# The first pair of the attention stage: its expert results loaded by SyncE, added by VectorE batch by batch, its masks behind its norms

## The chip, the cores and the metric

The kernel runs on one core of one Trainium2 chip. The metric is the device time of one execution in microseconds, as the median of several runs. The engines that the text names are TensorE (PE in the rows), VectorE (DVE), ScalarE (ACT), GpSimd (POOL) and SyncE (SP), which here only issues DMAs.

## The reference, cut to what matters

Sixteen batches of 512 tokens with 128 features go through four layers, each with a layer norm before it and a residual sum behind it: a message-passing layer over an adjacency, a mixture of experts, an attention layer over the same adjacency, and a second mixture of experts. The change lies where the second residual sum meets the third layer.

```python
x = x + gnn0(layernorm(x), adj)
x = x + ffn0(layernorm(x))       # two experts per token, each result times its weight
x = x + gnn1(layernorm(x), adj)  # attention
x = x + ffn1(layernorm(x))

def gnn1(h, adj):
    Wh = h @ W.T
    e = leaky_relu((Wh @ a1)[:, :, None] + (Wh @ a2)[:, None, :])
    e = where(adj == 0, NEG_BIG, e)
    return elu(softmax(e) @ Wh)
```

## The kernel before, in words

**Stages.** The first expert stage takes the tokens in groups of 512, each group to one expert. A group's results are scaled by VectorE (`result`, L1418) and written by GpSimd with indirect DMAs (`put_back`, L556) into `ys` in HBM: for each token two rows, copy 0 and copy 1, one for each of its two experts. The attention stage then works on eight pairs of batches, and the residual `x` of all tokens stays in SBUF (`xs`, 128 partitions, four tiles of 128x128 for a batch).

**The seam.** When all of `ys` has landed, GpSimd adds copy 0 and then copy 1 of each batch of a pair to `xs` by accumulating DMAs of 256 KB (`combine`, L525 to 537; copy 1 of a batch waits for its copy 0). VectorE takes mean and variance of the pair's eight tiles (`c_statistics`, `graph_statistics`: L1115, L1120, L1150), GpSimd raises the variance to the power -0.5 (`norm_power`, L510), VectorE makes the shift (`graph_shift`, L1154). ScalarE normalizes (`norm`, L600), TensorE transposes (`graph_t`, L815), ScalarE copies to SBUF (`graph_x`, L610), TensorE projects (`project_c`, L1015, and the row of scores, L1017), ScalarE copies the projection (`wh_part`, L715). The adjacency of a batch, 1 MB of integers, is loaded by SyncE (`load_adj`, L401, into one of two buffers, free once the mask of the batch two before is made) and turned into an additive mask by ScalarE (`mask`, L621). VectorE adds scores and mask with a row maximum (`c_sums`, L1447) and makes the biases of the exponentials (`c_bias`, L1460 to L1463).

**Then the loop.** `stream` runs `body_c` over the pairs. For each of eight blocks of 128 rows ScalarE takes two exponentials (`exps`, L742, L743), VectorE their maximum and row sum (`take_max`, L1469), TensorE transposes (L1043) and multiplies (L1053). Between the blocks stand the norm, masks and projection of the next pair, the statistics of the pair after that, and the routing of the pair before. Each engine's order of work is written out by hand, and every engine runs its list in order: an instruction that waits holds up all behind it.

**The order ahead of the loop, before.** SyncE: wait for all scatters, adjacency of batches 0 to 3, each as its buffer comes free. GpSimd: accumulations of pairs 0 and 1, the powers of both, then the loop. ScalarE: masks of batches 0 and 1, norm and transposed copies of both, the projection of batch 0. VectorE: statistics and shift of pair 0, then of pair 1 (whose tiles of statistics are one buffer with pair 0's, so it waits for the norm of pair 0), then the score sums and bias of batch 0. TensorE: transposes of both batches, projections of both. A second way to the power -0.5 exists in the kernel: `rsqrt` (L1127 to L1132), eleven dependent VectorE instructions, used in the first two stages.

The functions that the diff touches, and what calls them, with their line numbers:

Of the kernel before, what the change touches and what calls it, by code (L numbers as in the profile page):

```python
# [5 lines left out]
P = 128  # L6
NB, N, D = 16, 512, 128
T = N // P
# [68 lines left out]
def build(nc, x, adj, W1a, W2a, W1b, W2b, pack, pack2, b2rows, out):  # L77
    ctx = ExitStack()
    with ctx:
# [6 lines left out]
        def sems(prefix, names):  # L86
            return {n: sem(f"{prefix}_{n}") for n in names.split()}
# [24 lines left out]
        zt = sb("zt", [P, 16])  # L112
        cells = iter(range(15))

# [101 lines left out]
        C = sems("C", "adj0 adj1 k0 k1 y0 y1 conv u r nm xn tr xt proj wh sum bias e p rec ptr pt av fin mn ex add")  # L216
        R = [sems(f"R{l}", "u r xr hi rows t x lg mk d th pf pos sc0 sc1 cnt tiles cum row turned tab pad pad1 pad2 pad3 pad4") for l in range(2)]
        M = [sems(f"M{l}", "ld0 ld1 ld2 ld3 mt0 mt1 mt2 mt3 up gelu hi lo y yr sc0 sc1 sc2 sc3") for l in range(2)]
# [172 lines left out]
        def _(sp):  # L391
# [78 lines left out]
            def load_y(b, j):  # L470
                wait(sp, C["y1"], K * (b - 1))
                for k in range(K):
                    sp.dma_start(yb[j][:, k * N:(k + 1) * N],
                                 ys[bass.ds(b * N + k * TOK, N), :].rearrange("(p t) d -> p (t d)", t=T)
                                 ).then_inc(C[f"y{j}"], 16)

# [13 lines left out]
            scattered(0)  # L490

            load_adj(C, 0)
            load_adj(C, 1)
# [9 lines left out]
        def _(pool):  # L503
# [4 lines left out]
            def norm_power(i):  # L508
                pool.wait_ge(C["u"], i + 1)
                nc.gpsimd.tensor_tensor(rc[:, :], uc[:, :], mhalf[:, 0:TP], ALU.pow).then_inc(C["r"], 1)  # L510
# [18 lines left out]
            def combine(i, k):  # L529

                for j in range(2):
                    if k == 1:
                        pool.wait_ge(C[f"k{j}"], 16 * (i + 1))
                    b = 2 * i + j
                    nc.gpsimd.dma_start(xbatch(b), ys[bass.ds(b * N + k * TOK, N), :].rearrange("(p t) d -> p (t d)", t=T),
                                        accum_op=ALU.add).then_inc(C[f"{'ky'[k]}{j}"], 16)
# [27 lines left out]
            for k in range(4):  # L564
                pool.wait_ge(M[0][f"sc{k}"], 16 * (GS[0] // P) * len(range(k, NQS[0], 4)))
            for i in range(2):
                for k in range(K):
                    combine(i, k)
            norm_power(0)
            norm_power(1)  # L570
# [9 lines left out]
        def _(act):  # L580
# [7 lines left out]
            def norm(S, i, *parts):  # L588

                if S is A:  # L590
                    act.wait_ge(A["nm"], 1 + (min(i // 2, 2) if isinstance(i, int) else 2))
                    shift, scale, n0 = nA, rA, i * TP
                else:
                    wait_alone(act, (C["nm"], i + 1))
                    shift, scale, n0 = nm, rc, 0
                for j in parts:
                    wait(act, S["tr"], 2 * i + j - 1)
                    for t in range(T):
                        n = j * T + t
                        last = nc.scalar.activation(xn[j][:, t * D:(t + 1) * D], xtile(i * TP + n), ACT.Identity,  # L600
                                                    bias=shift[:, bass.ds(n0 + n, 1)], scale=scale[:, bass.ds(n0 + n, 1)])
                    last.then_inc(S["xn"], 1)
# [180 lines left out]

            for j in range(2):
                mask(C, j, j, 0)
            norm(C, 0, 0, 1)
            graph_x(C, 0, 0, 1)
            wh_part(0, 0)
            stream(act, body_c)
            experts(1)  # L790
# [4 lines left out]
        def _(pe):  # L795
# [261 lines left out]
            def body_c(i, o):  # L1057
                p = i - 1
                for q in range(2 * T):
# [19 lines left out]
                    if q == 7 and has(i + 1):  # L1079
                        project_c(2 * i + 3, 1)  # L1080

            graph_t(C, 0, 0)
            graph_t(C, 0, 1)
            project_c(0, 0)
            project_c(1, 1)
# [6 lines left out]
        def _(dve):  # L1092
# [59 lines left out]
            def graph_shift(i):  # L1152
                dve.wait_ge(C["r"], i + 1)
                nc.vector.scalar_tensor_tensor(col(nm[:, :]), v3(mvc[:, :], 2)[:, :, 0:1], -1.0, col(rc[:, :]),  # L1154
                                               ALU.mult, ALU.mult).then_inc(C["nm"], 1)
# [123 lines left out]
            def table(l):  # L1279
# [5 lines left out]
                nc.vector.tensor_tensor(tq[0:ne, 3:4], b[0:ne, 0:1], ecol[l][0:ne, :], ALU.add)  # L1285
                ch(nc.vector.tensor_scalar(nt[0][0:ne, :], b[0:ne, 0:P], float(g - 1), None, ALU.add))
                ch(nc.vector.tensor_scalar(nt[1][0:ne, :], nt[0][0:ne, :], g.bit_length() - 1, None, ALU.arith_shift_right))
# [150 lines left out]
            def c_statistics(i):  # L1438

                wait_alone(dve, (C["y0"], 16 * (i + 1)), (C["y1"], 16 * (i + 1)))  # L1440
                graph_statistics(i)

            def c_sums(b, j, t):
# [83 lines left out]

            c_statistics(0)
            graph_shift(0)
            dve.wait_ge(C["xn"], 2)  # L1530
            c_statistics(1)
            graph_shift(1)
            for t in range(T):
                c_sums(0, 0, t)
            c_bias(0, 0)
            stream(dve, body_c, ch, 40)
# [68 lines left out]
```

## Time and profile before

| | |
|---|---|
| median of 3 runs | 1060.6 us (1058.76 to 1065.66) |
| the profiled execution | 1059.97 us, its span 1058.3 us |
| busy share of the span | PE 73%, DVE 73%, ACT 55%, POOL 53% |
| mean granted TensorE clock | 0.853 of full speed |
| first expert stage ends (last matmul) | 490.6 us |
| first exponential of the attention stage | 540.07 us |

Times in the rows are microseconds from the span's start. In a row of the time order stand start, duration, engine, line, operation, tile written <- tiles read, shapes, count, and in brackets how long the engine was idle before it and what ended that. A clock of 1.00 is 2.4 GHz, 0.50 is 1.2 GHz.

### The profile page before, as it was taken

What the parts mean: (1) busy time and instruction counts of PE and PEld (TensorE: products, weight loads), DVE (VectorE), ACT (ScalarE), POOL (GpSimd) and SP (SyncE); (2) the same over time, 40 slices, a digit from 0 to 9 for tenths busy, and PEclk for the clock granted to TensorE, in tenths of its full rate; (3) what the DMA queues carried; (4) which work ended last, traced back from release to release, by engine and by line L of the source; (5) the groups of instructions that cost most, each with busy time, mean ns of one, the idle gap of its engine ahead of it and who ended that gap; (6) DMA issues with size and microseconds to landing.
All of it is one profiled execution on the core that took longest, in us unless ns stands there. A gap on an engine that the chain in (4) does not pass through costs nothing.

```text
span 1058.3 us, 25057 instructions
## 1 busy us (share of the span) xinstructions
PE 772.7 (73%) x6976; PEld 614.8 (58%) x6976; DVE 772.6 (73%) x2764; ACT 579.6 (55%) x1067; POOL 556.7 (53%) x526
## 2 busy tenths in 40 slices
PE   2366776646899999995066776767663488999996
PEld 1355665545477777774055666656563266777774
DVE  6788888874488888885046878787776266788885
ACT  3345555410466666662189988898971044455552
POOL 0006766776177777777312253354444445667666
PEclk9778778855899999998588888798985699999998
DMA  9913433114645544440834435353101577545442
GB/s 284 301 41 126 160 136 130 51 51 152 139 101 96 97 93 94 98 91 13 236 52 111 120 128 147 91 122 122 43 33 53 174 163 176 138 110 103 107 99 46
DMA packets 158656, 122.42 MB, mean 116 GB/s; under 512 B 105344, under 2 KB 121614, under 8 KB 158536
## 3 DMA queue, kind: packets, MB, share of 16 engines
q1 hardware_dynamic: 134920, 74.87, 27.8%
q0 software_dynamic: 21024, 41.07, 14.8%
q10 hardware_dynamic: 2592, 5.01, 1.4%
q8 instruction: 59, 0.97, 0.4%
q14 instruction: 61, 0.50, 0.2%
HBM read 61.23 MB, written 47.04 MB: 102 GB/s over the span
## 4 chain that ended last, share of the span: by engine, by line
PE 48%; DVE 20%; issue 13%; ACT 7%; POOL 6%; DMA 4%; DVEq 1%; SPq 1%; ACTq 0%; POOLq 0%
PE ps L938 7%; PE ps L953 6%; PE ps L952 6%; PE ps L934 6%; PE ps L954 6%; PE ps L935 6%; POOL slots L521 4%; PE ps L840 3%; PE ps L980 2%; DVE xr L1198 2%; ACT xn L600 2%; DMA xs<-ys 2%; PE ps L1053 2%; DVE stage L1447 2%; DVE st L1115 2%
## 5 line engine op out<-in xcount | busy, mean ns | idle before, releaser
L691 ACT ACTIVATE eb<-ps,cw 128x256 f32<-128x256 f32 (+1 forms) x392 | 205.6, 556 | 177.1 <-PE ps L938 168.3
L1409 DVE TENSOR_TENSOR adjF<-eb,adjI 128x512 f16<-128x512 f32 x274 | 191.7, 700 | 40.8 <-ACT adjI L695 32.7
L1408 DVE CAST adjI<-eb 128x512 f16<-128x512 f32 x235 | 110.3, 469 | 59.9 <-ACT eb L691 57.0
L521 POOL DMA_INDIRECT slots<-rows,posi x64 | 65.5, 1023 | 105.5 <-DVE posi L1273 87.2
L952 PE MATMUL ps<-wx,adjI 128*128 x624 | 112.5, 219 | 0.0
L954 PE MATMUL ps<-wx,adjF 128*128 x624 | 112.4, 219 | 0.0
L953 PE MATMUL ps<-wx,adjI 128*128 x624 | 112.4, 219 | 0.0
L556 POOL DMA_INDIRECT ys<-eb,idg x80 | 83.2, 1040 | 47.2 <-issue 26.4
L1043 PE MATMUL ps<-cw,stage 128*128 128x128 f32 x256 | 47.0, 312 | 73.1 <-DVE stage L1469 73.1
L556 POOL DMA_INDIRECT out_dram<-eb,adjI x60 | 66.5, 1109 | 50.2 <-DVE eb L1420 37.5
L556 POOL DMA_INDIRECT ys<-upd,idg x76 | 79.6, 1048 | 24.1 <-issue 24.1
L952 PE MATMUL ps<-wy,adjI 128*128 x472 | 88.4, 218 | 1.1 <-DVE eb L1420 0.5
L521 POOL DMA_INDIRECT slots<-wx,posi x64 | 68.5, 1071 | 35.5 <-DVE posi L1273 18.4
L954 PE MATMUL ps<-wy,adjF 128*128 x472 | 85.2, 219 | 0.0
L953 PE MATMUL ps<-wy,adjI 128*128 x472 | 85.1, 219 | 0.0
L1043 PEld LDWEIGHTS ps<-cw,stage 128*128 128x128 f32 x256 | 32.6, 158 | 87.7 <-DVE stage L1469 64.2
L521 POOL DMA_INDIRECT slots<-eb,posi x64 | 67.1, 1048 | 30.8 <-issue 20.2
L556 POOL DMA_INDIRECT out_dram<-upd,adjI x58 | 63.8, 1100 | 36.4 <-DVE upd L1420 25.4
L1053 PE MATMUL ps<-whE,stage 128*128 128x128 f32 x512 | 82.9, 315 | 0.0
L1053 PEld LDWEIGHTS ps<-whE,stage 128*128 128x128 f32 x512 | 76.4, 229 | 0.1
L874 PE MATMUL ps<-cw,xT 128*128 128x256 f32 x128 | 46.2, 524 | 41.2 <-DVE hl L1338 39.5
L1469 DVE SCALAR_TENSOR_TENSOR stage<-stage 128x512 f32<-128x512 f32 x64 | 44.0, 688 | 40.3 <-ACT stage L743 37.3
(215 smaller groups left out, 2340.4 us busy)
## 6 DMA issues: line engine op xcount, KB each, us to landing
adjI<-in_adj_dram SPq DMA_DIRECT2D x32, 1024.0 KB, 5.6
xs<-ys POOLq DMA_DIRECT2D x32, 256.0 KB, 4.4
adjI<-slots SPq DMA_DIRECT2D x59, 130.0 KB
slots<-padr ACTq DMA_DIRECT2D x18, 272.0 KB, 3.2
stage<-in_L_ffn_W_dram SPq DMA_DIRECT2D x3, 1024.0 KB, 9.5
slots<-padr SPq DMA_DIRECT2D x9, 288.0 KB, 2.5
slots<-padr POOLq DMA_DIRECT2D x6, 272.0 KB, 4.1
rows<-slots SPq DMA_TRANSPOSE x98, 3.6
```

The source lines that it names most:

```text
L521: nc.gpsimd.indirect_dma_start(slots[l], bass.IndirectOffsetOnAxis(ap=posi[w][:, c:c + 1], axis=0), held(l, w)[:, c * ROWS[l]:(c + 1) * RO ...
L556: nc.gpsimd.indirect_dma_start((ys, out.rearrange("b n d -> (b n) d"))[l], bass.IndirectOffsetOnAxis(ap=idg[l][k][:, WIDE[l] * h:WIDE[l] * ...
L691: last = nc.scalar.activation(place(l, hbuf(q), c), place(l, bank(q), c), ACT.Gelu, bias=bias, scale=1.0 / WS)
L934: nc.tensor.matmul(o, wh, xg[k4][:, 0:g], start=True, stop=False)
L938: last = nc.tensor.matmul(o, wl, xg[k4][:, 0:g], start=False, stop=True)
L952: nc.tensor.matmul(o, hhi[k][:, at:at + P], weight(l, e, own, 1, 0), start=(m == 0 and own == 0 and h == 0), stop=False)
L953: nc.tensor.matmul(o, hhi[k][:, at:at + P], weight(l, e, own, 1, 1), start=False, stop=False)
L954: last = nc.tensor.matmul(o, hlo[k][:, at:at + P], weight(l, e, own, 1, 0), start=False, stop=(c == 3 and h == g // P - 1))
L1043: last = nc.tensor.transpose(turned(q)[:, c * P:(c + 1) * P], part(2, q % T)[:, c * P:(c + 1) * P], idf[:, :])
L1053: last = nc.tensor.matmul(av(t), part(3, t)[:, c * P:(c + 1) * P], whE[j][:, c * (D + 1):c * (D + 1) + D], start=(c == 0), stop=(c == T - 1))
L1408: ch(nc.vector.tensor_copy(hi, hbuf(q)))
L1409: nc.vector.tensor_tensor(lo, hbuf(q), hi, ALU.subtract).then_inc(S["lo"], 1)
```

## The change

For pair 0 alone SyncE loads both copies of each batch into two buffers that the expert stage has left free (`yb`), ahead of the adjacency. VectorE adds them to `xs` batch by batch, makes the statistics of that batch and its power -0.5 with `rsqrt`, all in one chain (`c_first`), so that ScalarE can normalize batch 0 while VectorE works on batch 1. GpSimd accumulates pair 1 alone, and its power follows VectorE's statistics of pair 1, which now stand behind the score sums and bias of batch 0. ScalarE does for each batch norm, transposed copy, then mask; it names an exponential first, so that its table is loaded there. TensorE runs 16 matmuls on a bank that nobody reads, after the loads of batch 0, and projects batch 0 before it transposes batch 1. In `table` a maximum with 1 goes into an instruction that was there.

```diff
             def load_y(b, j):
-                wait(sp, C["y1"], K * (b - 1))
                 for k in range(K):
                     sp.dma_start(yb[j][:, k * N:(k + 1) * N],
                                  ys[bass.ds(b * N + k * TOK, N), :].rearrange("(p t) d -> p (t d)", t=T)
-                                 ).then_inc(C[f"y{j}"], 16)
+                                 ).then_inc(R[0][f"read{j}"], 16)
...
             scattered(0)
 
+            for j in range(2):
+                load_y(j, j)
             load_adj(C, 0)
             load_adj(C, 1)
...
-            for i in range(2):
-                for k in range(K):
-                    combine(i, k)
-            norm_power(0)
+            for k in range(K):
+                combine(1, k)
             norm_power(1)
             stream(pool, body_c)
...
-                    wait_alone(act, (C["nm"], i + 1))
+                    wait_alone(act, (R[0]["half"], 1) if isinstance(i, int) and i == 0 and parts == (0,) else (C["nm"], i + 1))
...
-            for j in range(2):
-                mask(C, j, j, 0)
-            norm(C, 0, 0, 1)
-            graph_x(C, 0, 0, 1)
+            nc.scalar.activation(zt[:, 14:15], off[:, 0:1], ACT.Exp)
+            norm(C, 0, 0)
+            graph_x(C, 0, 0)
+            mask(C, 0, 0, 0)
+            norm(C, 0, 1)
             wh_part(0, 0)
+            graph_x(C, 0, 1)
+            mask(C, 1, 1, 0)
             stream(act, body_c)
...
+            pe.wait_ge(R[0]["read0"], 16 * K)
+            pe.wait_ge(M[0]["yr"], NQS[0])
+            for _ in range(16):
+                nc.tensor.matmul(bank(7), low[:, P:2 * P], wx[0][:, 0:N], start=True, stop=True)
             graph_t(C, 0, 0)
+            project_c(0, 0)
             graph_t(C, 0, 1)
-            project_c(0, 0)
             project_c(1, 1)
             stream(pe, body_c)
...
-                ch(nc.vector.tensor_scalar(nt[0][0:ne, :], b[0:ne, 0:P], float(g - 1), None, ALU.add))
+                ch(nc.vector.tensor_scalar(nt[0][0:ne, :], b[0:ne, 0:P], 1.0, float(g - 1), ALU.max, ALU.add))
...
+            def c_first(j):
+
+                dve.wait_ge(R[0][f"read{j}"], 16 * K)
+                for k in range(K):
+                    ch(nc.vector.tensor_tensor(xbatch(j), xbatch(j), yb[j][:, k * N:(k + 1) * N], ALU.add))
+                lo, hi = j * T, (j + 1) * T
+                ch(sums_of(0, range(lo, hi)))
+                for t in range(lo, hi):
+                    last = nc.vector.bn_aggr(mvc[:, 2 * t:2 * t + 2], st6[:, 6 * t:6 * t + 6])
+                ch(last)
+                var = v3(mvc[:, 2 * lo:2 * hi], 2)
+                ch(nc.vector.tensor_scalar(col(uc[:, lo:hi]), var[:, :, 1:2], EPS, None, ALU.add))
+                rsqrt(rc[:, lo:hi], uc[:, lo:hi], T)
+                nc.vector.scalar_tensor_tensor(col(nm[:, lo:hi]), var[:, :, 0:1], -1.0, col(rc[:, lo:hi]), ALU.mult, ALU.mult
+                                               ).then_inc((R[0]["half"], C["nm"])[j], 1)
...
-            c_statistics(0)
-            graph_shift(0)
+            for j in range(2):
+                c_first(j)
+            for t in range(T):
+                c_sums(0, 0, t)
+            c_bias(0, 0)
             dve.wait_ge(C["xn"], 2)
             c_statistics(1)
             graph_shift(1)
-            for t in range(T):
-                c_sums(0, 0, t)
-            c_bias(0, 0)
             stream(dve, body_c, ch, 40)
```

The counts that GpSimd and VectorE wait for in the loop (`C["u"]`, `C["r"]`, `C["k.."]`, `C["y.."]`) are one lower for each pair, since pair 0 no longer adds to them.

## Rows read from the trace of the kernel before

**Rows 1.** Time order of SyncE from 500 to 560 us.

```profile
505.35 52.79 SPq L401 DMA_DIRECT2D adjI<-in_adj_dram  x6
```

**Rows 2.** Time order of GpSimd around the seam.

```profile
505.94 1.86 POOL L535 DMA_DIRECT2D xs<-ys  x2 [1.87 <-DMA ys<-upd,idg]
514.81 0.86 POOL L535 DMA_DIRECT2D xs<-ys  x1 [7.00 <-DMA xs<-ys]
...
526.83 2.00 POOL L510 TENSOR_TENSOR rc<-uc,mhalf 128x8 f32<-128x8 f32 x1
```

**Rows 3.** Time order of ScalarE from the first mask to the third.

```profile
517.45 2.00 ACT L621 ACTIVATE adjF<-adjI,off 128x2048 bf16<-128x2048 int32 x1 [4.16 <-DMA adjI<-in_adj_dram]
529.12 3.18 ACT L600 ACTIVATE xn<-xs,nm,rc 128x128 f32<-128x128 f32 x8 [9.68 <-DVE nm L1154]
...
537.33 1.28 ACT L742 ACT_TABLE_LOAD   x1
540.07 0.72 ACT L742 ACTIVATE stage<-stage,rowb 128x512 f32<-128x512 f32 x1 [1.45 <-DVE rowb L1463]
...
541.31 1.63 ACT L600 ACTIVATE xn<-xs,nm,rc 128x128 f32<-128x128 f32 x4
...
550.98 2.02 ACT L621 ACTIVATE adjF<-adjI,off 128x2048 bf16<-128x2048 int32 x1
```

**Rows 4.** The chain of waits at the seam: start us, us, what.

```profile
517.93 7.96 DMA xs<-ys
```

**Rows 5.** DMA issues at 505.35, 505.94, 513.32, 553.18: size, us to landing.

```profile
adjI<-in_adj_dram SPq DMA_DIRECT2D x1, 1024.0 KB, 5.9
xs<-ys POOLq DMA_DIRECT2D x1, 256.0 KB, 8.6
adjI<-in_adj_dram SPq DMA_DIRECT2D x1, 1024.0 KB, 8.0
adjI<-in_adj_dram SPq DMA_DIRECT2D x1, 1024.0 KB, 5.1
```

**Rows 6.** Time order of VectorE from the wait to pair 2's statistics.

```profile
522.73 1.65 DVE L1115 BATCH_NORM_STATS2 st<-xs 128x6 f32<-128x128 f32 x8 [31.22 <-DMA xs<-ys]
...
532.34 1.65 DVE L1115 BATCH_NORM_STATS2 st<-xs 128x6 f32<-128x128 f32 x8 [3.31 <-ACT xn L600]
...
536.69 0.17 DVE L1154 SCALAR_TENSOR_TENSOR nm<-mvc,rc 128x8 f32<-128x8 f32 x1 [1.75 <-POOL rc L510]
...
539.88 0.15 DVE L1463 SCALAR_TENSOR_TENSOR rowb<-ps,rowb 128x4 f32<-128x4 f32 x1
...
562.57 1.64 DVE L1115 BATCH_NORM_STATS2 st<-xs 128x6 f32<-128x128 f32 x8
```

**Rows 7.** Busy time by stretch: engines, granted clock, DMA share, GB/s.

```profile
506.00:509.00 3.00, 0.00 (x0) 0.00 (x0) 0.00 (x0) 0.00 (x0) 1.81 (x2) 0.50 0.74 215
540.00:560.00 20.00, 13.12 (x84) 10.69 (x85) 9.09 (x35) 19.80 (x36) 1.72 (x2) 0.92 0.44 103
660.00:680.00 20.00, 15.79 (x91) 13.88 (x91) 15.33 (x84) 18.48 (x36) 8.14 (x8) 0.67 0.41 75
```

**Rows 8.** Time order of VectorE: an add, and two dependent root steps.

```profile
33.66 0.69 DVE L1354 SCALAR_TENSOR_TENSOR xs<-upd,xs 128x512 f32<-128x512 f32 x1
...
61.35 0.17 DVE L1127 TENSOR_SCALAR tN<-ur 128x16 int32<-128x16 int32 x1
61.56 0.17 DVE L1128 TENSOR_SCALAR rr<-tN 128x16 int32<-128x16 int32 x1
```

**Rows 9.** Time order of TensorE: 24 bank-filling matmuls; the seam.

```profile
264.99 7.84 PE L964 MATMUL ps<-wx,cw 128*128 128x512 f16 x24 [0.37 <-DVE cw L1394]
...
530.83 1.12 PE L815 MATMUL ps<-cw,xn 128*128 128x128 f32 x4 [40.04 <-ACT xn L600]
...
533.27 1.94 PE L1015 MATMUL ps<-wC,xT 128*128 128x130 f32 x8
535.00 1.68 PE L1017 MATMUL ps<-xT,wS 128*128 128x512 f32 x2
```

More of the change, by code:

```diff
@@ L112, in build @@
         zt = sb("zt", [P, 16])
-        cells = iter(range(15))
+        cells = iter(range(12))
         stage = sb("stage", [P, 8192])
@@ L216, in build @@
         C = sems("C", "adj0 adj1 k0 k1 y0 y1 conv u r nm xn tr xt proj wh sum bias e p rec ptr pt av fin mn ex add")
-        R = [sems(f"R{l}", "u r xr hi rows t x lg mk d th pf pos sc0 sc1 cnt tiles cum row turned tab pad pad1 pad2 pad3 pad4") for l in range(2)]
+        R = [sems(f"R{l}", "u r xr hi rows t x lg mk d th pf pos sc0 sc1 cnt tiles cum row turned tab pad " + ("read0 read1 half", "pad1 pad2 pad3 pad4")[l])
+             for l in range(2)]
         M = [sems(f"M{l}", "ld0 ld1 ld2 ld3 mt0 mt1 mt2 mt3 up gelu hi lo y yr sc0 sc1 sc2 sc3") for l in range(2)]
@@ L508, in norm_power @@
             def norm_power(i):
-                pool.wait_ge(C["u"], i + 1)
+                pool.wait_ge(C["u"], i)
                 nc.gpsimd.tensor_tensor(rc[:, :], uc[:, :], mhalf[:, 0:TP], ALU.pow).then_inc(C["r"], 1)
@@ L532, in combine @@
                     if k == 1:
-                        pool.wait_ge(C[f"k{j}"], 16 * (i + 1))
+                        pool.wait_ge(C[f"k{j}"], 16 * i)
                     b = 2 * i + j
@@ L1152, in graph_shift @@
             def graph_shift(i):
-                dve.wait_ge(C["r"], i + 1)
+                dve.wait_ge(C["r"], i)
                 nc.vector.scalar_tensor_tensor(col(nm[:, :]), v3(mvc[:, :], 2)[:, :, 0:1], -1.0, col(rc[:, :]),
@@ L1438, in c_statistics @@
             def c_statistics(i):
-                wait_alone(dve, (C["y0"], 16 * (i + 1)), (C["y1"], 16 * (i + 1)))
+                wait_alone(dve, (C["y0"], 16 * i), (C["y1"], 16 * i))
                 graph_statistics(i)
+            def c_first(j):
[12 more added lines that the diff above has]
+                                               ).then_inc((R[0]["half"], C["nm"])[j], 1)
             def c_sums(b, j, t):
```

## The prediction, as put on record

> **What bounds the kernel now.** I read the chain of waits first, then the time order of each engine around the stretch in which it crosses a DMA, then what DMAs carried there. The stretch is the seam between the first expert stage and the attention stage. The last row of `ys` lands at about 505.3 us: SyncE's next load goes out then [rows 1], and GpSimd's first accumulating DMA at 505.94 [rows 2]. From there to the first exponential at 540.07 [rows 3] no engine is full; the chain runs through accumulating DMAs (one piece of 7.96 us, [rows 4]).
>
> Before, pair 0 goes: GpSimd issues copy 0 of both batches at 505.94; only when batch 0's has landed, 8.6 us later [rows 5], can copy 1 be issued, at 514.81 [rows 2]. VectorE waits 31.22 us and starts its statistics at 522.73 [rows 6], 17.4 us after 505.35. Its result is ready some 2.6 us later (as pair 1's below), at 525.3, but GpSimd takes up the power only at 526.83, for 2.00 us, behind issues for pair 1 [rows 2]. ScalarE's norm starts at 529.12 [rows 3]. After it VectorE does pair 1's statistics (532.34), waits for a second power until 536.69, and then the score sums and bias of batch 0, which end at 539.88 + 0.15 = 540.03 [rows 6]. ScalarE's exponentials start 0.04 later, and at 541.31 the norm of pair 1 [rows 3]. That norm is my mark: from there ScalarE is busy 19.80 of 20 us [rows 7], so what moves the mark moves the pairs behind it.
>
> **The change part by part.**
>
> *Loads of pair 0.* SyncE issues four loads of 256 KB (two copies, two batches) ahead of the adjacency, so they are the first 1 MB on its queue. Four more issues delay the adjacency's by some 1.6 us; it would wait behind those bytes anyhow. Landing: the first 1 MB on that queue, with the same two accumulating DMAs beside it, took 5.9 us now; alone 1 MB took 5.1 [rows 5]. So batch 1's rows are there by about 505.35 + 5.9 = 511.3, and batch 0's, the first half, between 508.3 (half of the 5.9, as if nothing in it were fixed) and 511.3. From 506 to 509 the engines moved 215 GB/s for 3 us, 645 KB [rows 7], over the 512 KB that are wanted, nearly all of it SyncE's; I take 509.2.
>
> That takes the loads to be first in their queue, which is read from the adjacency's row. The Trainium skill, page "DMA: Bandwidth & Descriptors", section "Issuing engines are not separate DMA queues", says that DMAs of every issuing engine run on the same 16 engines and interleave, so that issuing elsewhere saves only issue time; by it nothing is won by issuing from SyncE, and with landings at the accumulating DMAs' pace the sum would be 1052.1, the first rival below.
>
> *First part on VectorE (c_first), twice.* Two dependent adds of 128x512 at 0.69 + 0.04 (the gap is 0.21 from start to start of dependent 0.17 us instructions, less that [rows 8]): 1.46. Four statistics, half of 1.65, and a gap: 0.93. Four aggregates 0.36, EPS 0.21, eleven steps of the Newton root at 0.21 [rows 8]: 2.31, the shift 0.17. Sum 5.44. All dependent, all on the path: batch 0 ends at 509.25 + 5.45 = 514.7, batch 1 at 520.15. The work lies where VectorE was idle for 31.22 us, and replaces pair 0's statistics, power (2.00) and its place in GpSimd's queue.
>
> *Norms before masks on ScalarE.* Norm of batch 0: 514.8 to 516.4 (1.63 for four tiles [rows 3]). Transposes: four took 1.12 us at half clock [rows 9]; half of that at full. The copy of 128x512: an exponential of that size took 0.72 [rows 3]. So 517.7. Mask 0 then needs its adjacency, now the second MB on the queue: the second MB landed at 517.45 [rows 3]. So mask 0 runs 517.7 to 519.7 and hides the landing by a hair; if it lands late, it delays all behind it one for one. Norm of batch 1 520.2 to 521.9, whE 522.6, xT 523.3, mask 1 to 525.3. Its adjacency is the third MB; now the third was issued at 513.3 and took 8.0 [rows 5], so 521.3: hidden behind 523.3. First two exponentials 525.3 to 526.7.
>
> *VectorE behind it.* Score sums and bias took 540.03 - 536.86 = 3.17 [rows 6]. They start at 520.2 (c_first, mask 0 and the projection all end near there) and end at 523.4. Then pair 1's statistics: 534.94 - 532.34 = 2.60; the power and its hand-over 1.75; the shift 0.17 [rows 6]: 527.9. They need GpSimd's accumulation for pair 1. It is now the first on its queue, where pair 0's was, so it should land as that did, by 522.7 (VectorE's start [rows 6]), under 523.4: hidden by 0.7 us. VectorE's first maximum stands behind this wait for the power, and so does ScalarE's norm of pair 1, which is needed by the transposes of pair 1; the norm starts at 528.1. Against 541.31 that is **13.2 us earlier**; the maxima move by a like amount.
>
> *TensorE.* Its 16 added matmuls stand behind batch 0's loads and ahead of graph_t. 24 such took 7.84 us with the clock rising in them [rows 9]; 16 take two thirds of that, 5.2, at that mean, and less than the 7.84 in any case: from 509.2 to 514.4, at most 517.0, when the norm ends at 516.4. They cost nothing, at most 0.6 us on the way to mask 0. What they may bring: at half clock project_c of two batches took 533.27 to 536.68, 3.4 us [rows 9], so batch 0's alone, now before the transposes of batch 1, 1.7 to 3.4. I take it as over before 520.2; at worst the sums start 1.5 us later.
>
> *With one answer.* The Exp table (1.28 us) was loaded while ScalarE waited for the bias [rows 3]; ahead of the norms it lies in a wait as long: nothing either way, and if uncovered 1.3. Adjacency of pair 1 is issued after the masks, at 519.7 and 525.3 instead of 513.3 and (behind the mask that begins at 517.45) 519.5; 8.0 us [rows 5] gives 527.7 for batch 2, needed at 550.98 - 13.2 = 537.8 [rows 3]. GpSimd's accumulation for pair 2 goes out behind the second power, at about 528, wanted by statistics that ran at 562.57 [rows 6], now 549: 21 us for two accumulations in sequence, 17.2 at the 8.6 of the crowded one, hidden. The `max` in table() adds no instruction and no wait: 0.
>
> *Sum.* Profiled execution 1059.97 (span 1058.3 plus 1.7 around it) - 13.2 = **1046.8**. That execution stands 0.6 under the median of the runs, 1060.6. Bounds: rows at 508.3 give 14.1 saved, 1045.9; at 511.3 give 11.1, 1048.9; a cold projection takes 1.5 more, 1050.4. Where mask 1 is the limit (exponentials end at 526.7 and nothing waits for the power), 14.6 saved: 1045.4.
>
> **The rivals.**
>
> *Landings at the accumulating pace.* The four loads share engines with pair 1's accumulation and the adjacency. For: from 505.9 on GpSimd's 256 KB took 8.6 us [rows 5]. Against: 1 MB on SyncE's queue took 5.9 in that very window. Price: batch 0 at 514.5 instead of 509.2, 5.3 later: 7.9 saved, **1052.1**. It is what the rule named above would make of it. Here too belongs pair 1's accumulation landing some 5 us after 523.4.
>
> *The gain is given back.* The pairs behind settle on something that didn't move: GpSimd's queue, the adjacency, the stage's end. Against: the stage's loads are issued by masks and powers of the pairs before, so they move with it. **1058 to 1061.**
>
> *Slower: TensorE's clock.* Granted clock in the attention stage wanders, 0.92 in one stretch, 0.67 in another, with TensorE busy 13 to 16 of 20 us [rows 7]. A different phase at the start (matmuls, then gaps) could leave it at 1.2 GHz through the first pairs. Then 13.12 us of work at 0.92 become 24.1 at 0.5 in 20 us: TensorE is the bound and each 20 us become 24. The gain is gone after 3.3 such stretches; after six, 6 x 4.1 - 13.2 = 11.4 lost: **1071**. Against: ScalarE, busy 18 us or more in both stretches, sets the pace and gives TensorE the same pattern of work.
>
> *It doesn't do what it says:* pair 0's rows read before the last scatter would save more; the loads stand behind the wait for all scatters, so no.
>
> **How the numbers follow.** Forecast 0.78 (own range 1044 to 1050.4), slow landings 0.10 (1050 to 1054), given back 0.08, slower 0.04, the last one none. The time is the first case's: 1046.8. The range takes all of it and half of the second, with 1 us below the best bound for what the chain may shed besides: 1044 to 1053. A change within 1% (10.6 us, between 1050 and 1071.2) can't be told from none here; so faster 0.78 (the first case; its edge above 1050 and what of the second lies below it cancel), same 0.18 (the second and the third), slower 0.04.
>
> **What would show it.** Right: adds of 128x512 on VectorE from about 509, two chains of 5.4 us, the norm of batch 0 at 514.8, mask 0 at 517.7 waiting for nothing, the norm of pair 1 at 528.1, and every later pair 13 us earlier with the same length between. Wrong: first add after 512; mask 0 waiting for its adjacency; VectorE waiting for the accumulation of pair 1 past 523.4; the power taken late; the distance from the norm of pair 1 to the end grown by more than 3 us; a clock at 0.5 for 60 us behind the seam.

## The result, and the profile after

The changed kernel takes 1053.4 us (median of 19 executions, 1046.5 to 1060.3) against 1065.66 for the kernel before (median of 19, 1058.8 to 1068.5): a ratio of 0.9893 [0.9874, 0.9911], or 11.4 us less (9.5 to 13.4). The forecast was faster, at 1046.8 us, with a range that ended at 1053: the sign was right and 13.2 us of saving lie within the interval, but the absolute time was 6.6 us short and lies 0.4 above the range.

The profiled execution took 1051.35 us, with a span of 1049.8 (before 1059.97 and 1058.3). Its page, in busy us, share of the span and instructions, shows almost the same work in a shorter span:

```profile
PE 783.7 (75%) x6992; PEld 621.9 (59%) x6992; DVE 779.9 (74%) x2792; ACT 580.6 (55%) x1068; POOL 549.9 (52%) x521
```

The seam in time order, SyncE and GpSimd first (start us, us, instruction, idle time before it and what ended it). The four loads of `ys` go out from 505.27, ahead of the adjacency; GpSimd now issues pair 1's accumulations where pair 0's were [rows 2], and takes pair 1's power at once:

```profile
505.27 1.78 SPq L473 DMA_DIRECT2D eb<-ys  x4
...
505.87 1.86 POOL L537 DMA_DIRECT2D xs<-ys  x2 [1.89 <-DMA ys<-upd,idg]
...
507.09 18.19 SPq L402 DMA_DIRECT2D adjI<-in_adj_dram  x4
...
525.72 1.67 POOL L512 TENSOR_TENSOR rc<-uc,mhalf 128x8 f32<-128x8 f32 x1 [8.97 <-DVE uc L1157]
```

VectorE of the same stretch. Its wait for a DMA is 17.73 us where it was 31.22 [rows 6]; two chains of 5.3 us follow, then the score sums, then pair 1's statistics, with no wait over 0.2 us but that for the power:

```profile
509.14 1.42 DVE L1454 TENSOR_TENSOR xs<-xs,eb 128x512 f32<-128x512 f32 x2 [17.73 <-DMA eb<-ys]
...
514.29 0.16 DVE L1463 SCALAR_TENSOR_TENSOR nm<-mvc,rc 128x4 f32<-128x4 f32 x1
...
514.60 1.42 DVE L1454 TENSOR_TENSOR xs<-xs,eb 128x512 f32<-128x512 f32 x2
...
519.91 0.69 DVE L1470 CUSTOM_DVE_ANT_0 stage<-ps,adjF 128x512 f32<-128x512 f32 x1
...
523.04 1.65 DVE L1122 BATCH_NORM_STATS2 st<-xs 128x6 f32<-128x128 f32 x8
...
527.43 0.17 DVE L1161 SCALAR_TENSOR_TENSOR nm<-mvc,rc 128x8 f32<-128x8 f32 x1 [1.79 <-POOL rc L512]
```

ScalarE, with the mark of the prediction, the norm of pair 1, in the last row: 527.68 where it was 541.31 [rows 3]:

```profile
514.55 1.65 ACT L600 ACTIVATE xn<-xs,nm,rc 128x128 f32<-128x128 f32 x4 [25.02 <-DVE nm L1463]
...
517.50 2.00 ACT L621 ACTIVATE adjF<-adjI,off 128x2048 bf16<-128x2048 int32 x1
...
520.01 1.65 ACT L600 ACTIVATE xn<-xs,nm,rc 128x128 f32<-128x128 f32 x4 [0.50 <-DVE nm L1463]
...
522.89 1.99 ACT L621 ACTIVATE adjF<-adjI,off 128x2048 bf16<-128x2048 int32 x1
...
524.79 0.71 ACT L742 ACTIVATE stage<-stage,rowb 128x512 f32<-128x512 f32 x1
...
527.68 1.65 ACT L600 ACTIVATE xn<-xs,nm,rc 128x128 f32<-128x128 f32 x4 [1.57 <-issue]
```

And TensorE, with the 16 added matmuls ahead of the first transposes and batch 0's projection; the transposes took 1.12 us before [rows 9]:

```profile
509.16 5.35 PE L1088 MATMUL ps<-wx,cw 128*128 128x512 f16 x16 [18.48 <-DMA eb<-ys]
516.25 0.66 PE L818 MATMUL ps<-cw,xn 128*128 128x128 f32 x4 [1.74 <-ACT xn L600]
517.60 1.16 PE L1018 MATMUL ps<-wC,xT 128*128 128x130 f32 x8 [0.69 <-ACT xT L610]
```

So in this pair of traces the norm of pair 1 comes 13.6 us earlier. The norms of pairs 2 to 7 come 13.5, 13.5, 13.4, 13.4, 13.4 and 12.8 us earlier, the bank-filling matmuls that open the second expert stage 9.6, the end 8.5. These matmuls, before and after:

```profile
829.28 7.31 PE L964 MATMUL ps<-wy,cw 128*128 128x512 f16 x24 [0.91 <-DVE tab L1312]
819.65 7.14 PE L967 MATMUL ps<-wy,cw 128*128 128x512 f16 x24 [0.91 <-DVE tab L1319]
```

The gain is made where it was forecast; in this pair of traces 5 us of it are lost behind the mark, most from the last pair's norm on. Whether that belongs to the change was the first thing to settle.

### The profile page after: what moved, and what is told of

It reads as the page before. It is cut to its first block, busy times and chain, and to the rows that moved or that the text cites. A ratio compares the mean times of both kernels' runs of the same rounds, so it can differ in the third digit from the quotient of the medians.

```text
span 1049.8 us, 25119 instructions
## 1 busy us (share of the span) xinstructions
PE 783.7 (75%) x6992; PEld 621.9 (59%) x6992; DVE 779.9 (74%) x2792; ACT 580.6 (55%) x1068; POOL 549.9 (52%) x521
## 3 DMA queue, kind: packets, MB, share of 16 engines
q0 software_dynamic: 20448, 40.02, 14.1%
## 4 chain that ended last, share of the span: by engine, by line
PE 42%; DVE 14%; issue 10%; ACT 6%; POOL 5%; DMA 4%; SPq 3%; DVEq 0%; POOLq 0%; ACTq 0%
PE ps L941 6%; PE ps L956 5%; PE ps L955 5%; PE ps L937 5%; PE ps L957 5%; PE ps L938 5%; POOL slots L523 4%; PE ps L1056 2%; PE ps L983 2%; PE ps L843 2%; DVE stage L1470 1%; DMA rows<-slots 1%; DVE xr L1205 1%; PE ps L1046 1%; DVE ix L1239 1%
## 5 line engine op out<-in xcount | busy, mean ns | idle before, releaser
L523 POOL DMA_INDIRECT slots<-rows,posi x64 | 66.2, 1035 | 109.0 <-DVE posi L1280 90.7
L1046 PE MATMUL ps<-cw,stage 128*128 128x128 f32 x256 | 49.3, 324 | 72.4 <-DVE stage L1492 72.4
L1056 PE MATMUL ps<-whE,stage 128*128 128x128 f32 x512 | 86.3, 325 | 0.0
L558 POOL DMA_INDIRECT out_dram<-upd,adjI x58 | 64.6, 1114 | 33.0 <-DVE upd L1427 22.3
L1056 PEld LDWEIGHTS ps<-whE,stage 128*128 128x128 f32 x512 | 79.9, 238 | 0.0
## 6 DMA issues: line engine op xcount, KB each, us to landing
slots<-padr SPq DMA_DIRECT2D x9, 288.0 KB, 2.4
```

Of the source, the lines that this page charges most:

```text
L523: nc.gpsimd.indirect_dma_start(slots[l], bass.IndirectOffsetOnAxis(ap=posi[w][:, c:c + 1], axis=0), held(l, w)[:, c * ROWS[l]:(c + 1) * RO ...
L558: nc.gpsimd.indirect_dma_start((ys, out.rearrange("b n d -> (b n) d"))[l], bass.IndirectOffsetOnAxis(ap=idg[l][k][:, WIDE[l] * h:WIDE[l] * ...
L1046: last = nc.tensor.transpose(turned(q)[:, c * P:(c + 1) * P], part(2, q % T)[:, c * P:(c + 1) * P], idf[:, :])
L1056: last = nc.tensor.matmul(av(t), part(3, t)[:, c * P:(c + 1) * P], whE[j][:, c * (D + 1):c * (D + 1) + D], start=(c == 0), stop=(c == T - 1))
```

## Experiments

The stage lengths below are read from each kernel's trace. "Seam" runs from SyncE's first issue behind the last scatter to the norm of pair 1, "attention" from there to the bank-filling matmuls of the second expert stage; the last column is the time in that stretch at the lower clock (1.2 GHz), in us. The ratio is to the kernel before, timed beside it; a trace is one execution, the ratio rests on many.

| kernel | seam | attention | ratio | at 1.2 GHz |
|---|---|---|---|---|
| before | 36.0 | 288.0 | 1 | 103.7 |
| e1, before again | 36.8 | 289.8 | 1 | 91.9 |
| after | 22.4 | 292.0 | 0.9893 [0.9874, 0.9911] | 119.0 |
| e5, after again | 22.3 | 288.6 | 0.9856 [0.9837, 0.9876] | 95.1 |
| e6, 4 fillers | 21.8 | 293.4 | 0.9922 [0.9902, 0.9942] | 75.0 |
| e7, 8 fillers | 22.9 | 298.5 | 0.9939 [0.9917, 0.9961] | 54.4 |
| e2, no fill | 25.2 | 292.6 | 0.9880 [0.9842, 0.9917] | 111.7 |
| e3, loads late | 31.7 | 288.5 | 0.9960 [0.9935, 0.9986] | 90.8 |
| e4, masks first | 34.5 | 290.5 | 0.9963 [0.9937, 0.9990] | 113.0 |
| e8, statistics first | 26.3 | 290.2 | 0.9883 [0.9854, 0.9911] | 90.7 |
| e9, whole pair | 30.0 | 287.5 | 0.9940 [0.9909, 0.9971] | 96.4 |
| e10, GpSimd's adds | 30.3 | 291.6 | 0.9900 [0.9871, 0.9930] | 95.6 |
| e11, two queues | 24.0 | 293.9 | 0.9869 [0.9813, 0.9925] | 122.3 |

### Is part of the gain given back?

**Both kernels again, unchanged** (no edit).

> The kernel before, unchanged, profiled once more. The changed kernel's trace shows the norm of pair 1 at 527.7 us against 541.3, 13.6 us earlier, still 13.4 earlier at the sixth pair, and 9.6 earlier where the second expert stage starts. Theory 1 (the seam's gain is whole, and between 730 and 780 us the profiled execution of before had a better granted clock than is usual for it, 0.96 to 1.00 where the changed kernel had 0.56 to 0.84): this second execution of before lies near the median of many runs, 1065, and is longer than the first one behind the seam or in an expert stage, not at the seam: norm of pair 1 again at 541.3 within 0.5, and the way from there to the start of the second expert stage 288 us in the first one, now 290 to 294. Theory 2 (the changed kernel loses some 4 us at the end of the attention stage by its own doing): that way is 288 within 1 again.

> The changed kernel, unchanged, beside more executions of before. Six executions so far split alike by stage: from the start to the last scatter they differ by 2 us, from there to the norm of pair 1 by what was edited, from the norm of pair 1 to the second expert stage 288.0, 289.8, 292.0, 292.6, 288.5, 290.5 us, with the last pairs and the routing behind them 94.5 to 98.5, longer where the granted clock was at half for more of it (95.2, 94.5, 96.0 us with 40, 40, 44 us at half clock; 97.8, 98.4, 98.5 with 49, 54, 54). Theory 1 (the seam's 13.6 us pass through whole and the clock scatters each execution by several us): seam to norm of pair 1 22.4 within 0.5 again, norm of pair 1 to the second stage anywhere in 288 to 293, ratio between 0.987 and 0.990. Theory 2 (some 2 to 4 us are lost behind the seam by the change itself): that way 291 to 293 again, ratio 0.989 to 0.991.

The kernel before came at 1064.35 us, with 289.8 us of attention, 1.8 more than in its first trace. The changed one came at a ratio of 0.9856 [0.9837, 0.9876], 15.3 us less (13.2 to 17.4), with 288.6 us, 3.4 less than in its first. Its longer stage does not repeat: two traces of before give 288.0 and 289.8, two of after 292.0 and 288.6. So a loss of 4 us in every execution is not there; with two traces each, one of 1 or 2 us can't be excluded. The two comparisons, 11.4 and 15.3 us, lie on either side of the 13.6 of the seam.

**Does the clock make those differences?** In the last part of the stage, from the norm of pair 7 on, the longer traces had more time at 1.2 GHz in them: 94.5 us with 39.6 in e3, 95.2 with 40.0 before, 97.8 with 49.5 in e1, 98.4 with 54.0 after. So fillers, matmuls whose results nobody reads, were put behind each block's product, where TensorE idles, to hold its clock up.

```diff
                 last.then_inc(C["av"], 1)
+                wait(pe, C["fin"], q)
+                for _ in range(4):        # e7: 8
+                    nc.tensor.matmul(bank((t + 1) % 2)[:, 0:256], low[:, P:2 * P], low[:, :], start=True, stop=True)
```

> The changed kernel with four added 256-column matmuls behind each block's product with whE in the attention loop, on the product's other bank, which is free there; TensorE would else wait for VectorE's maximum. Theory (granted clock that falls to 1.2 GHz in parts of the loop costs time and makes the scatter): half-clock time between the norm of pair 1 and the second expert stage, 91 to 119 us so far, falls below 70, that way takes 283 to 288 us instead of 288 to 293, ratio 0.980 to 0.987, with less spread between executions than the 10 to 14 us of the changed kernel. Rival (ScalarE paces the loop and the clock only goes along): half-clock time falls, but the way stays at 288 to 293, ratio 0.988 to 0.990. Rival (fillers delay the transposes): above 293, ratio over 0.991.

> The same with eight added matmuls behind each block. If the clock is what costs: half-clock time below 40 us, the way 282 to 288 us. If eight (0.9 us at full clock, 1.7 at half) are more than the wait they fill: the way longer than with four, by up to 64 x 0.4 = 26 us.

The fillers did to the clock what was wanted. Stretch, length, busy us of PE, PEld, DVE, ACT, POOL, granted clock, DMA share, GB/s, for e5 (no fillers), e6 and e7:

```profile
544.00:816.00 272.00, 175.05 (x1166) 154.88 (x1166) 207.66 (x1013) 209.14 (x382) 107.76 (x95) 0.83 0.35 94
```

```profile
544.00:816.00 272.00, 195.16 (x1400) 169.72 (x1400) 204.59 (x998) 209.42 (x381) 104.44 (x92) 0.87 0.34 91
```

```profile
544.00:816.00 272.00, 208.72 (x1641) 181.78 (x1639) 201.82 (x991) 212.28 (x382) 102.25 (x90) 0.92 0.33 93
```

The clock rises, 0.83, 0.87, 0.92, and the stage gets longer, 288.6, 293.4, 298.5; both ratios are worse than e5's, measured beside them. A higher clock, bought so, shortens nothing. But the fillers may delay what stands behind them, which is the last rival of e6's expectation, and e6 came out as that rival has it (over 293 us, a ratio over 0.991). So the two runs don't say what the clock itself costs.

The other runs point to the clock without proving it. e8 below has 98.4 us behind the norm of pair 7 with only 36.1 at 1.2 GHz, which breaks the pattern of the last part. Over the whole stage, of the eleven traces without fillers the four with more than 110 us at 1.2 GHz took 290.5 to 293.9 us (mean 292.2), the seven with less 287.5 to 291.6 (mean 289.2). Whole executions go the same way: of the 51 executions of the kernel before whose clock is on record, the 10 with the lowest mean granted clock (up to 0.847) have a median of 1068.5 us, the 12 with the highest (from 0.853) 1064.5. Whether the clock makes these executions longer, and what makes it differ, stays open.

### What in the change makes the gain?

**e3: the same four loads, behind the first adjacency call.**

```diff
-            for j in range(2):
-                load_y(j, j)
             load_adj(C, 0)
+            for j in range(2):
+                load_y(j, j)
             load_adj(C, 1)
```

> The changed kernel with SyncE's four loads of expert results behind the first 1 MB of adjacency instead of ahead of it. Theory (what makes them land at 509 is the place in SyncE's queue): batch 0's rows land some 3 to 5 us behind, at 512 to 514.5, norm of pair 1 at 531 to 533, mask 0 without waiting, ratio 0.9893 + 4.5/1065 = 0.9935 (0.992 to 0.995). Rival (the DMA engines share themselves out and SyncE's issue alone counts): first add at 509 to 510, norm of pair 1 within 1 us of 527.7, ratio 0.989 to 0.990.

The expectation counted 1 MB for `load_adj(C, 0)`; it issues two batches, 2 MB, so the price came out at 9.3 us, not 3 to 5. The first add starts 13.3 us after SyncE's first issue, where it was 3.9:

```profile
507.38 0.93 SPq L402 DMA_DIRECT2D adjI<-in_adj_dram  x2
...
508.36 2.50 SPq L473 DMA_DIRECT2D eb<-ys  x4
...
520.64 1.42 DVE L1454 TENSOR_TENSOR xs<-xs,eb 128x512 f32<-128x512 f32 x2 [27.12 <-DMA eb<-ys]
...
539.04 1.65 ACT L600 ACTIVATE xn<-xs,nm,rc 128x128 f32<-128x128 f32 x4 [1.65 <-issue]
```

The same loads by the same engine, behind 2 MB, leave 4.7 of the seam's 14 us. What pays is that they go out ahead of the adjacency.

**e11: batch 1's two loads issued by ScalarE, on its own queue.**

```diff
-            for j in range(2):
-                load_y(j, j)
+            load_y(0, 0)
             load_adj(C, 0)
...
             nc.scalar.activation(zt[:, 14:15], off[:, 0:1], ACT.Exp)
+            for k in range(4):
+                act.wait_ge(M[0][f"sc{k}"], 16 * (GS[0] // P) * len(range(k, NQS[0], 4)))
+            for k in range(K):
+                act.dma_start(yb[1][:, k * N:(k + 1) * N],
+                              ys[bass.ds(N + k * TOK, N), :].rearrange("(p t) d -> p (t d)", t=T)
+                              ).then_inc(R[0]["read1"], 16)
```

> The changed kernel with batch 1's two loads issued by ScalarE, idle there, and batch 0's by SyncE. In the changed kernel's trace the DMA engines are busy 0.37 from 508 to 509 us and 0.89 in the next, and batch 1's rows come 5.4 us behind batch 0's, where 2.0 were expected. Theory (something in SyncE's one queue holds them up): no dip, batch 1's rows at 511 to 512, VectorE unchanged because it comes to them at 514.5 only, adjacency of batch 1 earlier than 522.7, norm of pair 1 at 527.7 within 0.5, ratio 0.985 to 0.990. Rival (the engines share themselves out with GpSimd's accumulation, whichever queue): dip and landing as they were.

```profile
506.91 0.83 SPq L473 DMA_DIRECT2D eb<-ys  x2
...
512.50 1.42 DVE L1459 TENSOR_TENSOR xs<-xs,eb 128x512 f32<-128x512 f32 x2 [19.44 <-DMA eb<-ys]
...
530.89 1.65 ACT L599 ACTIVATE xn<-xs,nm,rc 128x128 f32<-128x128 f32 x4 [1.66 <-issue]
```

Batch 1's rows are there sooner, as the theory had it: 5.7 us after the first issue (5.3 from an issue at 507.3), where they took 9.3. But batch 0's first add now comes 5.6 us after the issue instead of 3.9. Batch 1's follows at 517.73 without a wait, and the mark is 1.6 us later, where 0.5 at most was expected. So a second queue doesn't bring more: the batch that is wanted first is delayed. Until 509.5 ScalarE's queue moved 0.20 MB beside the 0.26 MB of SyncE's; but the adjacency, too, is issued sooner here, 0.9 us after the first load instead of 1.8, and the run doesn't separate the two. The time can't be told from the change's.

**e10: pair 0 accumulated by GpSimd as before, all else of the change kept** (batch by batch, root on VectorE, masks behind norms).

```diff
-            for j in range(2):
-                load_y(j, j)
             load_adj(C, 0)
...
-            for k in range(K):
-                combine(1, k)
+            for i in range(2):
+                for k in range(K):
+                    combine(i, k)
...
-                dve.wait_ge(R[0][f"read{j}"], 16 * K)
-                for k in range(K):
-                    ch(nc.vector.tensor_tensor(xbatch(j), xbatch(j), yb[j][:, k * N:(k + 1) * N], ALU.add))
+                dve.wait_ge(C[f"y{j}"], 16)
```

> The changed kernel with pair 0 accumulated by GpSimd as before, ahead of pair 1; VectorE then starts with the statistics, batch by batch; all else of the change stays, the order of norms and masks and the root on VectorE. Theory (of the 13.6 us some 10 are the loads that land at 509 instead of 521.5 and 522.7, the rest the root on VectorE and the order behind it): VectorE starts at 521.5, ends batch 1 at 529.5, the score sums follow, norm of pair 1 at 537 to 538, seam to norm of pair 1 32 us against 36.0 and 22.4; ratio 0.996 to 0.997. Rival (the order and the root carry most of it): 28 us or less. Rival (pair 1's accumulation, now second in GpSimd's queue, sets the end): 34 us or more.

```profile
506.07 1.86 POOL L535 DMA_DIRECT2D xs<-ys  x2 [1.89 <-DMA ys<-upd,idg]
...
514.84 0.86 POOL L535 DMA_DIRECT2D xs<-ys  x1 [6.90 <-DMA xs<-ys]
...
518.82 0.87 DVE L1121 BATCH_NORM_STATS2 st<-xs 128x6 f32<-128x128 f32 x4 [27.20 <-DMA xs<-ys]
...
522.61 0.86 DVE L1121 BATCH_NORM_STATS2 st<-xs 128x6 f32<-128x128 f32 x4
...
535.77 1.65 ACT L599 ACTIVATE xn<-xs,nm,rc 128x128 f32<-128x128 f32 x4 [2.11 <-issue]
```

Batch 0's statistics start at 518.82 where they started at 510.59 in the changed kernel, batch 1's at 522.61 instead of 516.05; the mark is 7.9 us later. So at the seam the loads that SyncE issues first, with VectorE's adds, carry about 8 of the 14 us; the other 6 are left to the order and the root, which no run tries alone. In the time this share doesn't show: 0.9900 [0.9871, 0.9930] can't be told from the change's ratio, and leaves out the 0.996 to 0.997 that was expected.

The edit also takes away two things at once, the kind of transfer and its place ahead of the adjacency. The adjacency goes out at 505.48 here, and batch 0 is in place 13.3 us behind that; the plain loads of e3, behind the same 2 MB, were there 13.3 us behind theirs. That speaks for the place rather than the kind, but no run has accumulating DMAs ahead of the adjacency.

**e9: loads and adds kept, but one statistics, root and norm for the whole pair.**

```diff
-            def c_first(j):
+            def c_first():
...
-                dve.wait_ge(R[0][f"read{j}"], 16 * K)
-                for k in range(K):
-                    ch(nc.vector.tensor_tensor(xbatch(j), ...))
-                lo, hi = j * T, (j + 1) * T
+                for j in range(2):
+                    dve.wait_ge(R[0][f"read{j}"], 16 * K)
+                    for k in range(K):
+                        ch(nc.vector.tensor_tensor(xbatch(j), ...))
+                lo, hi = 0, TP
```

> The changed kernel with the first part done for the whole pair at once: four adds, eight statistics, one root, and both norms behind it, instead of batch by batch. Batch 1's rows land at 514.6 us in the changed kernel's trace (8.0 us after their issue), not at 511.3 as I had put it. Theory (batch by batch pays because batch 0 is worked on while batch 1's rows are on their way): adds of batch 1 end at 516, the one shift at 521.1, norms from 521.2, score sums at 526, norm of pair 1 at 534, seam to norm of pair 1 28.5 to 30 us instead of 22.4; ratio 0.9875 + 6.8/1065 = 0.994. Rival (two roots of 2.2 us cost what the overlap saves): within 2 us of 22.4.

```profile
514.89 1.42 DVE L1455 TENSOR_TENSOR xs<-xs,eb 128x512 f32<-128x512 f32 x2 [3.30 <-DMA eb<-ys]
...
516.34 1.65 DVE L1122 BATCH_NORM_STATS2 st<-xs 128x6 f32<-128x128 f32 x8
...
521.40 1.65 ACT L600 ACTIVATE xn<-xs,nm,rc 128x128 f32<-128x128 f32 x4 [30.52 <-DVE nm L1464]
...
523.10 1.12 PE L818 MATMUL ps<-cw,xn 128*128 128x128 f32 x4 [7.71 <-ACT xn L600]
...
536.62 1.65 ACT L600 ACTIVATE xn<-xs,nm,rc 128x128 f32<-128x128 f32 x4 [3.22 <-issue]
```

The wait for batch 1's loads, 3.30 us, is open now, and mask 0 starts at 524.75 instead of 517.50. The mark is 7.6 us later: batch 0's chain pays because it runs while batch 1's rows are on their way, and because norm, transposes and mask 0 run beside batch 1's chain. Not all of the 7.6 us is this overlap: TensorE idles 7.71 us behind its 16 matmuls here, and its transposes run at 1.2 GHz (granted clock 0.50 from 523 to 528.7). By e2 below, where the same rows run at 1.2 GHz too, the clock may be up to 2.8 us of it, an estimate.

**e4: the masks ahead of the norms again.**

```diff
+            for j in range(2):
+                mask(C, j, j, 0)
             norm(C, 0, 0)
             graph_x(C, 0, 0)
-            mask(C, 0, 0, 0)
             norm(C, 0, 1)
             wh_part(0, 0)
             graph_x(C, 0, 1)
-            mask(C, 1, 1, 0)
```

> The changed kernel with ScalarE's two masks ahead of the norms, as before. Theory (the masks wait for the second and third MB on SyncE's queue, so norms behind them start at 520 to 522): ScalarE waits for the adjacency twice, norm of batch 0 at 521 to 522.5 instead of 514.6, norm of pair 1 at 534 to 535, 6 to 7 us later than 527.7, ratio 0.9893 + 6.8/1065 = 0.9957. Rival (VectorE's chain sets the end and hides the masks): norm of pair 1 within 1 us of 527.7, ratio 0.989 to 0.990.

```profile
518.98 2.00 ACT L621 ACTIVATE adjF<-adjI,off 128x2048 bf16<-128x2048 int32 x1 [27.95 <-DMA adjI<-in_adj_dram]
...
524.14 2.00 ACT L621 ACTIVATE adjF<-adjI,off 128x2048 bf16<-128x2048 int32 x1 [3.16 <-DMA adjI<-in_adj_dram]
...
526.05 1.63 ACT L600 ACTIVATE xn<-xs,nm,rc 128x128 f32<-128x128 f32 x4
...
527.73 1.11 PE L818 MATMUL ps<-cw,xn 128*128 128x128 f32 x4 [11.87 <-ACT xn L600]
...
541.25 1.65 ACT L600 ACTIVATE xn<-xs,nm,rc 128x128 f32<-128x128 f32 x4 [3.21 <-issue]
```

This one edit gives back 12.1 of the 14 us, nearly twice what was expected. With 1 MB of `ys` ahead of it the adjacency lands later, and everything behind the masks waits for it; and in the 11.87 us that TensorE then idles it falls back to 1.2 GHz (four transposes 1.11 us, 0.66 in the changed kernel). Early loads and late masks are one change, not two. The prices of single edits can't be added up either: e3, e4, e9 and e10 take back 9.3, 12.1, 7.6 and 7.9 us of the same 14.

**e2: without the 16 matmuls ahead of the first transposes.**

```diff
-            for _ in range(16):
-                nc.tensor.matmul(bank(7), low[:, P:2 * P], wx[0][:, 0:N], start=True, stop=True)
```

> The changed kernel without the 16 added matmuls. Theory (they cost nothing and lift the granted clock in time for the transposes and the projection of batch 0): transposes 1.1 us instead of 0.66, projection 3.4 instead of 2.0, the score sums start 1.5 us later than 519.9, norm of pair 1 at 529.2 instead of 527.7, ratio to before 0.9893 + 1.5/1065 = 0.991. Rival (idle filler, the end is set by VectorE alone): norm of pair 1 at 527.7 within 0.3, ratio 0.989. Rival (they delay the first transposes): earlier than 527.5.

```profile
517.07 1.09 PE L818 MATMUL ps<-cw,xn 128*128 128x128 f32 x4 [26.28 <-ACT xn L600]
...
518.84 2.10 PE L1018 MATMUL ps<-wC,xT 128*128 128x130 f32 x8 [0.69 <-ACT xT L610]
...
522.79 0.69 DVE L1468 CUSTOM_DVE_ANT_0 stage<-ps,adjF 128x512 f32<-128x512 f32 x1 [2.50 <-PE ps L1020]
...
530.56 1.65 ACT L600 ACTIVATE xn<-xs,nm,rc 128x128 f32<-128x128 f32 x4 [3.22 <-issue]
```

At 1.2 GHz the transposes take 1.09 us and the first half of the projection 2.10; with the 16 matmuls the same rows are 0.66 and 1.16. VectorE waits 2.50 us for the projection, and the mark is 2.8 us later (1.5 was expected; the other 0.3 is a later landing of the loads). In the whole time, 0.9880 [0.9842, 0.9917], 2.8 us can't be told apart.

**e8: pair 1's statistics ahead of the score sums again.**

```diff
-            for t in range(T):
-                c_sums(0, 0, t)
-            c_bias(0, 0)
             dve.wait_ge(C["xn"], 2)
             c_statistics(1)
             graph_shift(1)
+            for t in range(T):
+                c_sums(0, 0, t)
+            c_bias(0, 0)
```

> The changed kernel with VectorE's statistics and shift of pair 1 back in front of the score sums and bias of batch 0. Theory (VectorE's chain sets the norm of pair 1, and what stands ahead of the first exponentials delays them): statistics at 521.7, second shift at 526.3, bias at 529.4, first exponentials 529.5, norm of pair 1 at 530.8, 3.1 us later than 527.7; ratio 0.9893 + 2.9/1065 = 0.992. Rival (the order of the two doesn't matter, both are needed before the second block): norm of pair 1 within 0.5 us of 527.7.

```profile
523.83 1.64 DVE L1122 BATCH_NORM_STATS2 st<-xs 128x6 f32<-128x128 f32 x8 [2.52 <-DMA xs<-ys]
...
531.59 0.72 ACT L742 ACTIVATE stage<-stage,rowb 128x512 f32<-128x512 f32 x1 [5.31 <-DVE rowb L1486]
...
532.83 1.63 ACT L600 ACTIVATE xn<-xs,nm,rc 128x128 f32<-128x128 f32 x4
```

Now the wait for pair 1's accumulation is open, 2.52 us, and the exponentials stand behind it: the mark is 3.9 us later, with 3.1 expected. This shows when that accumulation lands, 523.83 with a first issue at 506.53: 17.3 behind it, 522.6 in the changed kernel's time, 0.5 us before it is wanted there. (The changed kernel's own trace agrees: its last accumulating DMA is issued at 515.89 and lands 6.7 us later.) In the time, 0.9883 [0.9854, 0.9911], the 3.9 us don't show against the change; 0.992 was expected.

Taken together: against a seam of 36.4 us (the mean of the two traces of before), the seams of e3, e4 and e9 are shorter by 4.7, 1.9 and 6.4 us, and their ratios are worth 4.3, 3.9 and 6.4; those of after, e5, e2, e8 and e11 by 10.1 to 14.1, worth 11.4 to 15.3. Only e10 gained more in the time, 10.7 [7.5, 13.8], than its seam shows, 6.1, and its whole interval lies above that; its traced execution was the slowest of its seven, and why the two differ stays open. With that exception, and within intervals that are 4 to 12 us wide, what moves the mark moves the end by about as much.

## Why the prediction was right, and where it was wrong

**The step that failed is the base of the sum.** The sum takes its 13.2 us from the profiled execution, 1059.97, and notes that this stands 0.6 under the median: it took one execution and a median of three as the kernel's time. Of 70 timed executions of the kernel before, 4 took 1060.6 or less; the medians of the four groups are 1065.66, 1065.17, 1065.42 and 1067.38. From 1065.66 the same 13.2 gives 1052.5, against 1053.4. Of the 6.6 us that were missing, 5.7 are the base and 0.9 the saving (13.2 against a difference of medians of 12.3). The range was built from costs at the seam alone, with no term for the base, though the three times shown already spread over 6.9 us: the largest unknown of the sum was in plain sight and not counted. Bad luck made it worse: two of those three times are among the four lowest of the 70.

That 1053.4 lies in the range given for the rival with slow landings (1050 to 1054) doesn't bear that rival out: its mechanism, batch 0 at 514.5, isn't there; the first add starts at 509.14.

**The seam, step by step.**
- *Batch 0's rows*, 509.2 forecast, 509.14 measured. That they agree so closely is luck, as the even 215 GB/s of its reasoning isn't what happened: 508 KB moved from 506 to 508, and from 508 to 509 the DMA engines' share was 0.37. Stretch, length, the engines' busy us, granted clock, DMA share, GB/s:

```profile
506.00:508.00 2.00, 0.00 (x0) 0.00 (x0) 0.00 (x0) 0.00 (x0) 1.73 (x2) 0.50 0.85 254
...
508.00:509.00 1.00, 0.00 (x0) 0.00 (x0) 0.00 (x0) 0.00 (x0) 0.00 (x0) 0.50 0.37 76
...
510.00:514.00 4.00, 4.00 (x14) 1.62 (x13) 3.55 (x20) 0.00 (x0) 0.73 (x1) 0.66 1.07 256
```

- *Batch 1's rows*, "by 511.3": wrong by 3.3. The last of the four loads landed 8.0 us after its issue, at 514.6, where the adjacency's row of 5.9 for 1 MB [rows 5] had been carried over; the four loads spread the megabyte over four issues, with accumulations and the adjacency beside them:

```profile
adjI<-in_adj_dram SPq DMA_DIRECT2D x1, 1024.0 KB, 10.4
...
eb<-ys SPq DMA_DIRECT2D x1, 256.0 KB, 8.0
```

  It cost 0.15 us at most, as VectorE came free from batch 0 at 514.45; the forecast had 3.4 us of cover there and the kernel has none. e9 shows the price when batch 0's chain doesn't lie ahead of it, 3.30.
- *The two chains* took 5.31 each, 5.44 forecast; the norm of batch 0 started at 514.55 (514.8) and that of batch 1 at 520.01 (520.2).
- *The masks* started at 517.50 (517.7) and 522.89 (523.3). The first adjacency landed 10.4 us behind its issue at 507.09 (the row above), at 517.5, "by a hair" as forecast. In e8 the first mask does wait, 0.35 us.
- *The score sums* took from 519.91 to 523.04 (520.2 to 523.4), *pair 1's accumulation* was hidden by 0.5 us (0.7), the *power* and its hand-over were taken at once (shift at 527.43), and the *mark* stood at 527.68 (528.1).
- *The 16 matmuls* took 5.35 us (5.2), "cost nothing", and may bring 1.5: e2 shows 2.8, as the projection, the transposes and both copies behind them wait at the lower clock.
- *What follows the mark* moves with it: the same length between, within what two traces of one kernel differ by (e1, e5).

**The rule on issuing engines.** In e11 ScalarE's queue moved 0.20 MB until 509.5 beside the 0.26 MB of SyncE's. The page "DMA: Bandwidth & Descriptors", section "Issuing engines are not separate DMA queues", of the Trainium skill says that transfers run on the same 16 engines whichever engine issued them, and interleave; e11 agrees with that. e3 is about the order within one queue: the same loads from SyncE, behind 2 MB, leave the first add 13.3 us behind the first issue. The use made of the rule ahead of the runs, that the loads would then land at the accumulating DMAs' pace, is what fell: those landed their second copy 12.8 us after the first issue in e10 (518.82 against 506.07), the plain loads of the same batch were done 3.9 us after theirs.

**The other rivals.** *Given back*: seen in the first pair of traces (13.6 at the mark, 8.5 at the end), not in the second (15.9 and 16.9), so no such loss is shown to be the change's. *Slower by the clock*: granted clock did wander, with 119 us at 1.2 GHz behind the mark against 104 before, but the kernel didn't become slower. That raising the clock in e6 and e7 made it no faster settles nothing here, as the fillers have a price of their own.

## What to carry to other kernels

Before setting a saving against a time, look at how far single executions of the same kernel lie apart, and let the range hold that too: here the saving was forecast within 2.1 us of both measurements (11.4 and 15.3) and the time missed by 6.6. At a seam where no engine is full, put the bytes that are wanted first at the head of a queue and let the chain of the first half run while the second half lands; but look at what these bytes push back (here the adjacency), since its reader has to move behind with it, or most of the gain is lost.

## What the runs showed that was not expected

- Two accumulating DMAs of 256 KB in sequence, issued behind 2 MB of adjacency, put batch 0 in place 12.75 us after the first issue (e10); two plain loads ahead of the adjacency and two adds of 0.7 us did it in 3.9 + 1.4 = 5.3 us.
- Four equal loads of 256 KB from one queue, issued within 1.8 us, landed after 2.6 us (the first) and 8.0 us (the last). Between 508 and 509 the DMA engines' share fell to 0.37, with the later loads issued by 507.1 and two adjacency DMAs by 508.3; at the same place it was 1.01 before. In e11 the dip, from 511 to 512, was to 0.75. What causes it stays open.
- Fillers that raised the granted clock of the attention stage from 0.83 to 0.92 lengthened it by 10 us (e5, e7).
